# A new order of calls in the head of a cross-attention and mixture-of-experts kernel

**Profile.** How to read it: one execution, slowest core, us unless ns; L and a number is a source line. 1 busy time by engine, 2 the same in 40 slices (tenths; PEclk the granted TensorE clock), 3 DMA queues, 4 the chain that set the end, 5 groups by cost and what they waited for, 6 DMA issues and landing times. The chain is left out here.

```text
span 153.9 us, 4090 instructions
## 1 busy us (share of the span) xinstructions
PE 130.5 (85%) x1379; PEld 95.3 (62%) x1379; DVE 132.2 (86%) x511; ACT 82.2 (53%) x159; POOL 63.4 (41%) x129
## 2 busy tenths in 40 slices
PE   0384593579999998799999999978999999999991
PEld 0263483435775665355687767756777878778770
DVE  4699999679598889999989999999999997796773
ACT  3269198468044116727899805795873244744320
POOL 8319326198988568975923122426200000000000
PEclk9999567559999879999999999999999999999999
DMA  4999366021111002000000000000200020002002
GB/s 145 286 271 229 71 169 159 12 44 33 19 38 42 9 18 51 8 8 0 0 4 6 0 0 4 0 0 0 75 0 0 2 72 0 2 0 72 0 0 68
DMA packets 13284, 7.38 MB, mean 48 GB/s; under 512 B 1696, under 2 KB 12976, under 8 KB 13264
## 3 DMA queue, kind: packets, MB, share of 16 engines
q1 hardware_dynamic: 12816, 6.83, 18.2%
q10 hardware_dynamic: 448, 0.30, 0.6%
HBM read 4.83 MB, written 1.05 MB: 38 GB/s over the span
## 5 line engine op out<-in xcount | busy, mean ns | idle before, releaser
L1500 DVE SCALAR_TENSOR_TENSOR xs<-bank,comb,xs 128x128 f32<-128x128 f32 x128 | 35.9, 342 | 5.5 <-PE bank L1015 5.4
L1015 PEld LDWEIGHTS bank<-w,hh 128*128 128x128 f32 x280 | 35.5, 191 | 6.4 <-issue 1.6
L1015 PE MATMUL bank<-w,hh 128*128 128x128 f32 x280 | 37.3, 278 | 0.6 <-DVE xs L1500 0.4
L996 PE MATMUL bank<-xnT,w 128*128 128x512 f16 x120 | 31.5, 379 | 0.9 <-DVE hh L1481 0.9
L653 ACT ACTIVATE hh<-bank 128x512 f32<-128x512 f32 x36 | 21.0, 594 | 19.6 <-PE bank L996 19.4
L960 PEld LDWEIGHTS bank<-vx,ct 64*64 64x64 f32 x512 | 16.2, 134 | 4.3 <-issue 2.7
L960 PE MATMUL bank<-vx,ct 64*64 64x17 f32 x512 | 17.8, 208 | 0.2 <-DVE ct L1336 0.2
L996 PEld LDWEIGHTS bank<-xnT,w 128*128 128x128 f16 x120 | 11.3, 98 | 8.2 <-issue 1.7
L409 POOL TENSOR_TENSOR kw<-vx,tok 128x128 f32<-128x128 f32 x32 | 12.6, 425 | 5.8 <-DVE tok L1326 3.4
L916 PE MATMUL bank<-qblk,kT 128*64 128x512 f16 x96 | 14.2, 410 | 0.6 <-issue 0.4
L1336 DVE SCALAR_TENSOR_TENSOR ct<-bank,dd 128x512 f32<-128x512 f32 x16 | 10.9, 685 | 2.0 <-PE bank L916 1.6
(11 more groups left out here) (135 smaller groups left out, 232.6 us busy)
## 6 DMA issues: line engine op xcount, KB each, us to landing
xs<-in_x SPq DMA_DIRECT2D x4, 256.0 KB, 5.7
cx<-in_ctx SPq DMA_DIRECT2D x4, 256.0 KB, 6.0
qblk<-qT SPq DMA_DIRECT2D x32, 32.0 KB, 2.0
w<-in_w SPq DMA_DIRECT2D x2, 512.0 KB, 4.5
mr<-in_mr SPq DMA_DIRECT2D x2, 384.0 KB, 7.1
out<-xs SPq DMA_DIRECT2D x3, 256.0 KB, 2.3
gl<-in_gl SPq DMA_DIRECT2D x1, 384.0 KB, 5.3
mr<-pm SPq DMA_DIRECT2D x12, 8.0 KB, 1.9
```

Of the source, the lines that this page charges most:

```text
L996: ins = pe.matmul(pH[e % 2][:, :], w12[:, u, e], xnT2[:, f % 2, v], start=(i == 0), stop=(i == 2))
L1015: ins = pe.matmul(pO[n % 2][:, t * P:(t + 1) * P], hh[:, e, t * P:(t + 1) * P], w2[:, e], start=True, stop=True)
L1500: ins = V.scalar_tensor_tensor(ob[:, a], src[:, t * P:(t + 1) * P], comb[:, f % 2, t, e:e + 1], (ob if e else x2)[:, a], ALU.mult, ALU.add)
```

**Old kernel.**

| measure | value |
|---|---|
| time, median of 3 runs | 155.16 us |
| time of the profiled execution | 155.67 us |
| span of the profiled execution | 153.9 us |
| busy, TensorE matmul (PE) | 130.5 us (85%) |
| busy, VectorE (DVE) | 132.2 us (86%) |
| busy, ScalarE (ACT) | 82.2 us (53%) |
| busy, GpSimd (POOL) | 63.4 us (41%) |

**Computes.**

```python
gate_in = concat([layernorm(x), ctx, ctx])
i = gate_in @ Wi.T + bi                  # per head and token
f = gate_in @ Wf.T + bf
csum = cumsum(log_sigmoid(f))
Dt = where(tril, csum[:, None] - csum[None, :], -inf) + i
max_d = max(Dt, -1);  D = exp(Dt - max_d)
C = (q @ k.T) * D / 4
h = (C @ v) / (maximum(abs(sum(C)), exp(-max_d)) + 1e-6)
x = x + groupnorm(h) * gn_w + gn_b
x = x + top2_of_8_experts(layernorm(x)) + sigmoid(gate) * shared_expert(layernorm(x))
```

**Patch.** The four lists of calls are put in another order over the head. The clearing of the last query plane moves from GpSimd to ScalarE, and that of plane 2 to the front on GpSimd. One group's normalisation (group 3) moves from VectorE to ScalarE. On TensorE the turn of the first gates, the first factors and the first two `pairs` go ahead of the turn of the second gates. On SyncE the rows of sequences 0 and 1 go ahead of the expert weights, and `load_up` ahead of `load_down`. The second scores bank is now `pO[1]` instead of `pO[0]`, and the waits follow from that. The diff, cut to its core:

```diff
 def scores_bank(b, t):
-    return pO[0] if b < EARLY and t else pS
+    return pO[1] if b < EARLY and t else pS
...
 # SyncE
             q_planes(0, 1)
+            m_rows(0)
+            m_row(0)
+            g_rows(0)
+            g_rows(1)
+            load_up()
             load_down()
-            load_up()
-            g_rows(0)
-            m_rows(0)
-            g_rows(1)
-            m_row(0)
             q_planes(1, 0)
...
 # GpSimd
             clear_planes(1)
+            clear_planes(2)
             root(0)
             shift(0)
             root(1)
             root(2)
             shift(2)
-            clear_planes(2)
-            clear_planes(3)
             root(3)
+            shift(3)
             g_planes(0)
...
 # ScalarE
+            def clear_last_planes():
+                act.wait_ge(consts_in, 16)
+                A.activation(qblk[:, QB - 1].rearrange("p a h s -> p (a h s)").bitcast(f32),
+                             one.to_broadcast([P, 2 * H * S // 2]), ACT.Copy, scale=0.0).then_inc(zeros_last, 1)
...
             exp_table()
+            clear_last_planes()
             ctx_high(0)
...
             normalise(2)
+            magnitude(0)
+            softplus(0)
             q_high(1)
             ctx_high(3)
-            magnitude(0)
+            normalise(3)
             q_copy(1)
-            softplus(0)
             q_high(2)
+            factors(0)
             centred(2)
-            centred(3)
+            floor_factor(0)
             q_high(3)
             q_copy(2)
-            factors(0)
+            centred(3)
             q_copy(3)
-            floor_factor(0)
+            decay(0, 0)
+            decay(0, 1)
             magnitude(1)
             softplus(1)
-            decay(0, 0)
-            decay(0, 1)
             factors(1)
...
 # TensorE: turn_factors(hf), scores(b, t), down(f, e)
                 if hf:
                     pe.wait_ge(vx_ready, NG)
+                    pe.wait_ge(ct_ready, scored[0])
...
                 elif t:
-                    pe.wait_ge(gg_ready, 2)
+                    pe.wait_ge(vx_ready, NG)
+                if t and 1 <= b < EARLY:
+                    pe.wait_ge(tok_ready, 2)
...
                 elif n == 0:
                     pe.wait_ge(ffn_in, 16 * 4)
-                    pe.wait_ge(ct_ready, TPB * EARLY)
+                    pe.wait_ge(gg_ready, 2)
                 else:
                     pe.wait_ge(tok_ready, 2)
+                    pe.wait_ge(ct_ready, TPB * EARLY)
...
             gates(0, 0)
+            turn_gates(0)
             turn_q(1)
             turn_ctx(3)
-            turn_gates(0)
             turn_q(2)
             gates(1, 1)
             centre(2)
+            turn_q(3)
+            turn_factors(0)
             centre(3)
-            turn_q(3)
             gates(1, 2)
             gates(1, 3)
-            turn_gates(1)
-            turn_factors(0)
             pairs(0, 0)
             pairs(0, 1)
+            turn_gates(1)
             states(0)
...
 # VectorE
             q_low(0)
+            ctx_low(2)
+            gate_tokens(0)
             normalise(1)
-            ctx_low(2)
             stats(3)
-            gate_tokens(0)
             moments(3)
-            q_low(1)
-            ctx_low(3)
             forget(0)
-            normalise(3)
             cumulate(0)
-            q_low(2)
             log_gate(0)
             running_max(0)
+            q_low(1)
+            m_high(0)
+            m_low(0)
+            max_of_decay(0)
+            q_low(2)
+            ctx_low(3)
             q_low(3)
-            m_high(0)
+            token_factors(0)
             gate_tokens(1)
-            max_of_decay(0)
-            m_low(0)
             forget(1)
-            token_factors(0)
             cumulate(1)
             split_router()
             log_gate(1)
```

More of the change, by code:

```diff
@@ L181, in xattn_moe @@
         g_in = [sem(f"g_in{b}") for b in range(B)]
-        zeros_set, zeros_late, ones_set = sem("zeros_set"), sem("zeros_late"), sem("ones_set")
+        zeros_set, zeros_late, zeros_last, ones_set = sem("zeros_set"), sem("zeros_late"), sem("zeros_last"), \
+            sem("ones_set")
         stats1_ready, var1_ready, rstd1_ready = sem("stats1_ready"), sem("var1_ready"), sem("rstd1_ready")
@@ L262, in q_planes @@
                 if i % 2:
-                    sp.wait_ge(zeros_late, QB - 1)
+                    sp.wait_ge(zeros_late, 2)
+                    sp.wait_ge(zeros_last, 1)
                 else:
```

**Outcome.** New time over old: 1.0417, so slower.

The changed kernel takes 162.91 us (median of 4 runs, 162.03 to 164.69), against 155.35 us before: a ratio of 1.0417 with a 95% interval of 1.0355 to 1.0480. It is slower by 7.6 us. Ratios here leave out executions more than 1.5% above the fastest of their kernel; the executions spread more than is usual, as their mean granted clocks do.

A forecast was written before the change was run, and what follows sets the result against it. VectorE was taken to bound the kernel from the head to about 107 us, TensorE after it. Terms of -0.2 - 0.8 + 0.6 + 1.2 summed to about +0.8 us: 155.9 us, range 153.0 to 157.9.

The forecast's parts named there:

- VectorE sheds 4.4 us of work: VectorE in the head: 3.3 us go from group 1's normalisation with memsets elsewhere, 1.1 us as group 3 moves to ScalarE.
- VectorE can't use it, as the second gates (sequences 2 to 7) come no earlier: Head: second gates still wait for q_low(3) and busy ScalarE; forget(1) at about 28.8 us against 29.04, 0.2 us gained.
- The weights, sent behind the rows, hold split_router for 0.6 us; the 0.8 us wait of masked_states(0) goes: End of head: load_down lands at 31 to 33 us, split_router loses 0.6 to 2.5 us; masked_states(0) saves 0.8 us.
- turn_factors(1) must follow weigh_scores(0, 1), as both use one bank: 1.2 us: Batch 0's chain: states(1) starts some 0.8 us after that product instead of before its end, 1.2 us lost.
- The sum, +0.8 us, with TensorE as in the kernel before: Whole kernel: terms -0.2 - 0.8 + 0.6 + 1.2 give about +0.8 us, 155.9 us forecast.
- The other side, 152.8 us: Head: weights land before split_router, second gates come 2 us earlier than counted: 152.8 us; faster by over 1% given 0.24.

**Why the prediction was wrong.**

The main cause: TensorE's clock. In the new order the first rows and factors come early, so TensorE has states(0), the pairs and the first scores done at 31.8 us and then idles for 3.76 us, until VectorE hands it the first states. The clock falls from 2.4 to 1.2 GHz in that stretch and stays low to 51 us, and the chain of batch 0, which VectorE waits for, runs at half speed. With one wait added ahead of states(0), so that the same work starts at 33.6 us, behind an idle stretch and not ahead of it, the kernel took 157.96 us in place of 162.91 (1.0079 of the time before, interval 1.0025 to 1.0133, in place of 1.0417). The chain is read from the start of VectorE's second product with the scores of batch 0, `weigh_scores(0, 1)`, to that of its sum `y` for batch 0. There the low clock costs 3.6 us (9.18 us in the new kernel, 5.56 with the wait added and the same shared bank), and the shared bank of scores 1.24 us (5.57 us in the kernel before with the bank alone moved, against 4.33). The bank is the smaller part: with it put back alone the kernel still took 163.59 us.

The steps of the prediction:

- *VectorE sheds 4.4 us of work.* Right in the rows: the normalisation of group 1 fell from 4.35 to 1.10 us with GpSimd's memsets gone from beside it, and group 3 (1.09 us) moved to ScalarE; VectorE's busy time over the whole span fell by 3.4 us (132.2 to 128.8). The Trainium skill, page "SBUF — State Buffer", section "Who interferes with whom", says that VectorE and GpSimd share a pair of ports that one of them locks for a whole instruction, `tensor_scalar` being among the operations that can ask for it; the trace agrees, with 1.10 us for the operations alone and 4.35 us beside 3.54 us of memsets.
- *VectorE can't use it, as the second gates (sequences 2 to 7) come no earlier.* Right, if a little kind: forget(1), which takes them up on VectorE, started at 29.45 us (28.8 forecast, 29.04 before), behind waits of 1.94 and 2.14 us.
- *The weights, sent behind the rows, hold split_router for 0.6 us; the 0.8 us wait of masked_states(0) goes.* Both came true, with 0.50 us and none left. At weigh_scores(0, 1) the new kernel was 0.24 us behind, where the terms so far said 0.4 us ahead (-0.2 for forget(1), -0.8 + 0.6); forget(1), 0.4 us later in place of 0.2 us earlier, is as large as this difference.
- *turn_factors(1) must follow weigh_scores(0, 1), as both use one bank: 1.2 us.* Right at full clock: 1.24 us, with the bank alone moved in the kernel before.
- *The sum, +0.8 us, with TensorE as in the kernel before.* This is the step that failed. The prediction carried the durations that TensorE had from 37 to 39 us in the kernel before, at full clock, over to the new order and so left out a term of 3.6 us. That it said slower, as came true, is in good part luck: 3.6 of the 6.7 us that the span grew are a term that it did not have. It had noted that the first work comes some 5 us earlier, but not that this leaves TensorE with nothing to do while VectorE works on the second gates. It also called VectorE the bound there; in the new trace VectorE waits 6.65 us for TensorE between 38.8 and 47.3 us.
- *The other side, 152.8 us, if the second gates come 2 us earlier and the weights land in time.* The gates came 0.4 us later, and the weights were waited for.

Of the 6.7 us that the span grew, 5.1 lie before the `y` of batch 0 (0.24 + 1.24 + 3.6). The other 1.6 us arise later: 0.5 between the sums of batches 0 and 1 (5.47 us in place of 4.97), where the clock is still low up to 51 us, and 1.1 between the sums of batches 3 and 4 (12.54 us in place of 11.41), where the new trace has its second low stretch, from 65 to 71 us. Over all eight traces (the kernel before, the new one and six variants of them) this last interval grows with the time at low clock in it: 11.26 and 11.41 us with none, 11.58 and 11.61 with some 3.4 us, 12.28 to 12.78 with 5.5 to 6.5 us. No run changed that stretch alone, so that the clock sets it is read from the traces and not shown by a test.

The Trainium skill, page "TensorE: Matmul & The Clock Gate", section "HAM oscillation — how this bites in real kernels", tells of waits that bring the clock down between bursts of work, so that each burst starts cold. The trace agrees for the idle stretch of the new kernel from 31.8 us on (granted clock from 1.00 to 0.50).

What stays open: why the clock comes back where it does, and why the executions of a kernel differ in it, most of all with 15 extra matmuls put into the idle stretch (156.59 to 164.08 us).

**What to carry to other kernels.**

Work brought forward on an engine leaves a hole where it was taken from. On TensorE ask what comes behind the hole: if it is the chain that others wait for, the clock may have fallen by then, as it did here in 3.76 us of idle, and starting the work later can be faster than starting it early (157.96 us against 162.91). So a forecast takes TensorE's durations at the clock that the new order will have, not at that of the old rows. And a rise in an engine's busy time with no work added (137.2 us against 130.5 here) is a sign to look at its clock first.

**What was not expected of the hardware.**

In the new kernel TensorE is busy without a gap in every window of 1 us from 39 to 50 us, and the clock stays at 0.50 all that time. In the kernel before it rose during a busy stretch that began at 31.6 us and was at 1.00 by 36 us. Being busy in the profile did not bring the clock back here as soon as there. And 15 extra matmuls in the idle stretch, whose result nobody reads, gave 156.6 us in one execution and 164.1 in another, where the new kernel without them took 162.9.
